# Moving the loads of queries, keys and values later in the sync queue's order of a pair

## What was changed

In each pair of the sync engine's program the low transpose of unit 6 of the pair before, the high transpose of unit 0 and the store of the projected tile now stand ahead of the loads of queries, keys and values. The transfers themselves, their waits and the other engines' programs stay the same.

```diff
                         if before:
                             move_lo(c1, p1, 5)
                             move_hi(c1, p1, 6)
+                        if before:
+                            move_lo(c1, p1, 6)
+                        if there(pair, PAIRS):
+                            move_hi(c, p, 0)
+                        cc, mo = tile_at(c, p)
+                        if there(cc * CT + mo, TILES):
+                            sp.wait_ge(proj_done, cc * CT + mo + 1)
+                            sp.sem_inc(loads, 1)
+                            sp.dma_start(p_scr[cc, mo], proj[:, :]).then_inc(proj_stored, 16)
                         if there(pair + 1, PAIRS):
                             wait(sp, scores_ready, PU * pair)
                             sp.sem_inc(loads, 1)
...
                                 k_load(kc // NCH, kp)
                             else:
                                 sp.sem_inc(k_landed[kp], 16)
-                        if before:
-                            move_lo(c1, p1, 6)
                         if there(pair + 1, PAIRS):
...
                                 v_load(vc // NCH, vp)
                             else:
                                 sp.sem_inc(v_landed[vp], 32)
-                        if there(pair, PAIRS):
-                            move_hi(c, p, 0)
-                        cc, mo = tile_at(c, p)
-                        if there(cc * CT + mo, TILES):
-                            sp.wait_ge(proj_done, cc * CT + mo + 1)
-                            sp.sem_inc(loads, 1)
-                            sp.dma_start(p_scr[cc, mo], proj[:, :]).then_inc(proj_stored, 16)
                         if there(pair, PAIRS):
                             move_lo(c, p, 0)
                             move_hi(c, p, 2)
```

## The program it belongs to

```python
Q = _conv(x, Wq, 1)          # 1x1
K = _conv(x, Wk, r)          # 2x2, stride 2
V = _conv(x, Wv, r)
# 8 heads of 64 channels, n = 4096 queries, nr = 1024 keys
attn = jnp.einsum('bhnd,bhmd->bhnm', Qh, Kh) * scale + bias
attn = jax.nn.softmax(attn, axis=-1)
out = jnp.einsum('bhnm,bhmd->bhnd', attn, Vh)
p = _conv(out, Wproj, 1)     # 1x1
p = batch_norm(p)            # moments over batch and space
y = x + p
return layer_norm(y)         # over channels
```

## The kernel as it stood

| what | value |
|---|---|
| median of 3 runs | 4979.79 us (4978.93 to 4992.52) |
| the profiled execution's own time | 4980.36 us |
| its span | 4978.6 us |
| busy: TensorE (PE) | 4070.7 us, 82% |
| busy: VectorE (DVE) | 2788.6 us, 56% |
| busy: ScalarE (ACT) | 2573.8 us, 52% |
| busy: GpSimd (POOL) | 2107.8 us, 42% |
| queue of the sync engine (q1), share of 16 DMA engines | 61.6% |

### Its profile

The page is one execution under the profiler, slowest core; times in us unless marked ns, Lnnn a source line. Parts: engine busy times, 40 slices in busy tenths (PEclk is TensorE's granted clock), DMA queues, the critical chain, the costliest instruction groups (busy, mean ns, idle before and its releaser), DMA issues. The chain is left out here.

```text
span 4978.6 us, 76259 instructions
## 1 busy us (share of the span) xinstructions
PE 4070.7 (82%) x22680; PEld 2645.4 (53%) x22680; DVE 2788.6 (56%) x2974; ACT 2573.8 (52%) x4464; POOL 2107.8 (42%) x1714
## 2 busy tenths in 40 slices
PE   7999997997787777777878777787877778778787
PEld 6787786885444444444444444444444444444332
DVE  2202204444666666566666666666656666666599
ACT  2101102434555655565666555655655656566587
POOL 5454450002444444444454444444444444444353
PEclk9999998998888988888889888988888888898898
DMA  4222224777766667776676676666667676666797
GB/s 131 81 74 80 80 67 173 287 291 216 130 120 130 132 124 143 151 135 122 129 135 123 144 155 128 131 126 131 130 137 156 131 133 125 127 135 131 231 345 265
DMA packets 1556548, 736.36 MB, mean 148 GB/s; under 512 B 1366769, under 2 KB 1415921, under 8 KB 1554161
## 3 DMA queue, kind: packets, MB, share of 16 engines
q1 hardware_dynamic: 1504944, 706.99, 61.6%
q10 hardware_dynamic: 51264, 25.18, 1.7%
HBM read 237.02 MB, written 159.39 MB: 80 GB/s over the span
## 5 line engine op out<-in xcount | busy, mean ns | idle before, releaser
L836 PE MATMUL vt_ps<-pt_hi,v_sb 128*64 128x512 f16 x4096 | 783.9, 466 | 559.5 <-DMA pt_lo<-half_lo 399.6
L997 DVE TENSOR_REDUCE neg_max<-s_ps 128x1 f32<-128x1024 f32 x1024 | 1201.9, 1214 | 64.9 <-PE s_ps L762 38.9
L1063 POOL CAST half_hi<-probs 128x1024 f16<-128x1024 f32 x384 | 398.2, 1037 | 1627.2 <-ACT probs L930 1627.2
L896 ACT ACTIVATE pt_hi<-g_ps 128x512 f16<-128x512 f32 x640 | 380.8, 595 | 1078.4 <-PE g_ps L791 1078.2
L762 PE MATMUL s_ps<-k_sb,q_in 64*128 64x512 f32 x6144 | 885.7, 420 | 56.6 <-issue 36.6
L989 DVE SCALAR_TENSOR_TENSOR pt_lo<-g_ps,pt_hi 128x512 f16<-128x512 f32 x640 | 437.9, 684 | 864.3 <-ACT pt_hi L896 864.3
L1066 POOL TENSOR_TENSOR half_lo<-probs,half_hi 128x1024 f16<-128x1024 f32 x384 | 818.9, 2132 | 30.7
L762 PEld LDWEIGHTS s_ps<-k_sb,q_in 64*128 64x128 f32 x6144 | 555.5, 192 | 256.2 <-issue 134.5
L836 PEld LDWEIGHTS vt_ps<-pt_hi,v_sb 128*64 128x64 f16 x4096 | 254.2, 128 | 815.4 <-issue 733.3
L930 ACT ACTIVATE t_probs<-s_ps,neg_max 128x1024 f32<-128x1024 f32 x384 | 427.3, 1113 | 249.2 <-DVE neg_max L997 249.0
L836 PE MATMUL vt_ps<-pt_lo,v_sb 128*64 128x512 f16 x2048 | 484.3, 460 | 0.0
(11 more groups left out here) (105 smaller groups left out, 6524.9 us busy)
## 6 DMA issues: line engine op xcount, KB each, us to landing
q_scr<-q_sb SPq DMA_DIRECT2D x128, 512.0 KB, 2.9
q_in<-q_scr SPq DMA_DIRECT2D x128, 512.0 KB, 4.1
x_in<-x SPq DMA_DIRECT2D x63, 1024.0 KB, 8.0
p_scr<-proj SPq DMA_DIRECT2D x128, 256.0 KB, 2.4
p_in<-p_scr SPq DMA_DIRECT2D x32, 1024.0 KB, 7.4
out<-o SPq DMA_DIRECT2D x32, 1024.0 KB, 5.2
xq_in<-x SPq DMA_DIRECT2D x31, 1024.0 KB, 5.7
k_sb<-k_scr SPq DMA_DIRECT2D x16, 1024.0 KB, 6.5
```

The source lines that it names most:

```text
L836: mm = nc.tensor.matmul(v_ps[own, :], v_sb[:, p, mt, v, own], pt[:, p % 2, hh, mt, :], start=(mt == 0 and n == 0), stop=(mt == MT - 1 and ...
L896: nc.scalar.mul(pt_hi[place(p, k, half)], g_ps.rearrange("p (t n) -> p t n", n=P), P_SCALE).then_inc(gt_hi_done, 1)
L997: nc.vector.tensor_reduce(neg_max[:, k % 4:k % 4 + 1], slot(phase, p, k)[:, :], AX.X, ALU.max, negate=True).then_inc(max_done, 1)
L1063: nc.gpsimd.tensor_copy(half_hi[:, buf, :], probs_at(p, k)).then_inc(half_hi_done[buf], 1)
```

## Measured

Change in run time: -6.9%.

The changed kernel took 4637.86 us (median of 4 runs, 4635.42 to 4647.14), the kernel before 4985.44 us (4 runs, 4978.93 to 4992.52). The ratio is 0.9306, 95% interval 0.9285 to 0.9327: 6.9% faster.

What follows compares the result with a forecast made beforehand. The prediction took TensorE to bound the attention stage, idling before its product for a DMA transpose. From 4980 us it took 280 for shorter holes and 130 for the clock, added 80 for lost slack: 4650 us, range 4520 to 4790 us.

Steps and rivals of the forecast that it cites:

- TensorE is the bound, and the hole is the low transpose of unit 6: Attention stage: TensorE sets the pace; its product waits for unit 6's low part to be transposed, 4.4 us each time.
- Shorter holes: TensorE's idling before the product: transpose issued first saves 2.2 us a pair, 280 us in all.
- 0.5 us of issue order: Sync queue: the queries' load is issued before the low transpose; putting the transpose first removes 0.5 us a pair.
- The 1.8 us: Traced pair: TensorE starts 5.1 us after issue, median transpose lands after 3.3; surplus blamed on the queries' load ahead.
- The moved load is not on the path: Sync queue: the queries' load moves about 3 us later, but is wanted a whole pair later.
- The clock: Attention stage, mean granted clock 0.88: holes of 2 us instead of 4.3 leave the clock up more often, 130 us gained.
- 80 us given back by the other engines' lost slack: Attention stage: ScalarE, VectorE and the sync queue lose slack when pairs shorten, taking back 80 us.
- The slower outcome: Sync queue: transposes hold the landing, the load delays later transfers; 0.3 us lost per pair, 5020 us; chance of slower 0.04.

## Looking back

### Why the prediction was right, and where its terms were off

The main cause of the gain is one line's place in the sync engine's order. TensorE sets the pace of the attention stage and stood idle once in nearly every one of the 128 pairs, ahead of its product of probabilities and values, until the last low half-block of the pair before (of unit 6, one of a pair's eight blocks of probabilities) had been transposed by a DMA. That idle time is called the hole here. With that transpose issued ahead of the 512 KB load of the next queries and of the 1 MB load of keys at a change of batch, and nothing else changed, the kernel took 4619.42 us against 4971.59 us, a ratio of 0.9294, the same within the intervals as the whole change (0.9306).

- **TensorE is the bound, and the hole is the low transpose of unit 6.** Right. The other engines' busy times didn't change, and the span of the profiled run fell by 333.3 us, which TensorE's idle time ahead of the product (257.7 us less) and its busy time (76.7 us less) make up between them.
- **Shorter holes: forecast 2.2 us a pair, 280 us in all.** Right in mechanism, slightly high. Mean holes went from 4.49 to 2.37 us, and the idle time fell by 257.7 us. The forecast made it of 0.5 us of issue order and most of 1.8 us of the queries' load's bytes. Measured, the time from the data being ready to the issue fell from 0.92 to 0.32 us, so 0.6 us, and the time from issue to TensorE's start fell from 5.24 to 3.73 us, so 1.5 us. Without the 11 pairs of the next point it fell from 5.01 to 3.73 us, so 1.3 us, and their holes from 4.23 to 2.37 us.
- **The load of keys.** The forecast left it out, and priced every pair like one ordinary pair. In 11 pairs at the changes of batch 1 MB of keys stood ahead of the transpose besides the queries, and their holes were 7.11 us on average. At 2.37 us they save about 52 us (11 times 4.74), a fifth of what the holes gave back.
- **The 1.8 us were put down to the load's bytes ahead on the same engines.** That was argued from one pair; the runs show it. In pairs without a load of keys, with 16 KB, 256 KB and 512 KB of the queries' load ahead of the transpose, TensorE started 3.57, 4.05 and 5.01 us after the issue; with none ahead 3.73 us, and with the whole load directly behind it 3.60 us. With 512 KB of queries and 1 MB of keys ahead it was 7.54 us. In this queue, bytes ahead of the transpose delay it and bytes behind it don't. The Trainium skill, "DMA: Bandwidth & Descriptors", section "Queues, rings and completion order", says that on each SDMA engine the descriptors of a queue are consumed in ring order; these six numbers agree with it.
- **The moved load is not on the path.** Right: nothing waited for the queries' load in either trace, though it went out 3.7 us behind the transpose in the traced pair.
- **The clock: forecast 130 us.** Mis-sized. TensorE's busy time fell by 76.7 us. The forecast took holes of 2 us to leave TensorE's clock at its higher level (2.4 GHz) more often, which happened, but in a minority of pairs: the first part of the product took 3.4 us or more in 114 of 124 measured pairs before and still in 79 of 127 after; it took under 2.4 us, as at the full clock, in 5 and in 18. A hole of 2.60 us was still followed by a granted clock of 0.50, the lower level. The Trainium skill, "TensorE: Matmul & The Clock Gate", section "What's actually happening", has it that the throttled state is the default and that activity releases it; the lower clock behind most holes agrees with it in direction.
- **80 us given back by the other engines' lost slack.** This step failed, though it did not decide the outcome: the two TensorE terms already add up to 334.4 us of the span's 333.3 us, so next to nothing was given back. TensorE's idle time ahead of the scores went from 56.6 to 58.5 us and ahead of its own transposes (the turns) from 21.1 to 20.5 us.
- **The slower outcome (transposes themselves hold the landing, and the queue falls behind).** It didn't come. The transposes do take most of the time: with nothing but transposes ahead, the one that TensorE waits for still landed 3.3 us after its issue on average in the changed kernel, and holes of 2.4 us are left. But the load's new place made nothing slower. An order that does cost time was tried: with unit 0's transpose and the store ahead of the low transpose of unit 6, and the load ahead of it too, the kernel took 5419.03 us in one run, against 4971.59 us.

The forecast of 4650 us is close to 4637.86 us partly because two terms that were off cancelled: 53 us too much for the clock, 80 us given back that weren't, and 22 us too much for the holes. The 22 us hide a further offset: the ordinary pairs gave less than forecast, and the load of keys, left out, gave about 52 us.

### What to carry to other kernels

In this queue, which one engine issues in order, the transpose paid for the bytes ahead of it (1.4 us more with 512 KB than with 16 KB) and not for those behind it. Look also for loads that stand there in a few rounds only: 1 MB of keys in 11 pairs made a fifth of the gain in idle time. For each load ask when it is wanted, and put what has a full stage of slack behind the transfer that the bounding engine waits for; then look for work with a wait of its own (here another transpose, whose data was ready 2.0 us later in the traced pair of the slow order) and keep that behind it too. Where the bounding engine is TensorE, add to a hole's length what its lower clock costs afterwards, sized from rows of the same kernel.

### What the runs showed of the hardware

- The clock's cost grows with the hole and then hardly at all. At mean holes of 2.23, 2.37, 3.06, 3.53, 4.49 and 7.73 us, TensorE's busy time for the same matmuls was 3990.6, 3994.0, 4022.1, 4051.6, 4070.7 and 4077.0 us (the second and the fifth on one chip, the others on another). From 2.4 to 4.5 us of hole it rose by 76.7 us; 3.2 us more of hole added 6.3 us. In the last of these kernels no first part ran at the full clock (none under 2.4 us in 128 pairs; 5 of 124 at 4.49 us), so little was left to lose: a longer hole there cost its own length and hardly more: against the kernel before, the span was 438.6 us longer and the idle time ahead of the product 429.8 us.
- The delay is not quite in proportion to the bytes ahead: in pairs without a load of keys, 240 KB more (16 to 256 KB) added 0.48 us, the next 256 KB 0.96 us, and in the kernel before 1 MB of keys on top 2.5 us. Why the second step costs more wasn't tried.
- A small load is not free ahead of a transfer, but its price is in the issue, not in the landing: in the same pairs 16 KB added nothing from issue to start (3.57 us against 3.60 us with none ahead), but 0.54 us from the data being ready to the issue (0.84 against 0.30 us). In the traced pairs the sync engine issues the load first, for 0.3 to 0.5 us, and the transpose right behind it.
